# Wide node tables by fp32 products in two row halves of TensorE's array, instead of three bfloat16 products

### What does this kernel compute?

```python
x = _layernorm(x + _L0_gnn_ref(...))           # sum of weighted neighbours, then a 64x64 product
x = _layernorm(x + _L1_gnn_ref(...))           # relu(x[src] + edge_attr), summed, then a 64x64 product
x = _layernorm(x + _L2_gnn_ref(...))           # 32 relations:
    rel_weight = einsum('rb,bio->rio', coeff, basis)
    out[target] += (x[src] @ rel_weight[edge_type])      # then / in_degree
    out = out / in_degree + x @ self_weight + bias
x = _layernorm(x + _L3_gnn_ref(...))           # 16 relations:
    transformed = einsum('nd,rdo->nro', h, weight)
    agg = segment_sum(transformed[src, rel_type] * norm, dst)
    return relu(agg)
```

### Which lines change?

The three-part splitting of features and weights is gone. Features are transposed as they are, in fp32, two neighbouring columns in one 128x128 transpose, so that even columns come to lie in partitions 0 to 63 and odd ones in 64 to 127. Each piece of 512 table columns is then one fp32 product over 64 rows of the array, in the lower or upper half; the pieces of the two columns of a pair alternate. PSUM is used in four pieces of one bank, not two of two banks, and ScalarE copies one bank at a time. Table tiles are four, not three. Groups are of at most four columns (seven groups), not five (six). The self term of layer 2 becomes one fp32 product per column, added in three instructions.

```diff
-    G = 5
-    SIZES = [[5, 5, 5, 5, 3, 2], [2, 3, 5, 5, 5, 5], [2, 3, 5, 5, 5, 5], [5, 5, 5, 5, 3, 2]]
+    G = 4
+    SIZES = [[4, 4, 4, 4, 4, 3, 2], [2, 4, 4, 4, 4, 4, 3], [2, 4, 4, 4, 4, 4, 3], [4, 4, 4, 4, 4, 3, 2]]
-    Y = 3
+    Y = 4
...
-        def y_ps(h):
-            return psB[:, (h % 2) * 2 * BANK:(h % 2 + 1) * 2 * BANK]
+        def y_ps(u):
+            return psB[:, (u % 4) * BANK:(u % 4 + 1) * BANK]
...
+        def pieces(layer, g):
+            quarters = range(WIDE[layer][0] * D // BANK)
+            cols = group(layer - 1, g)
+            together = [range(c, min(c + 2, cols.stop)) for c in range(cols.start, cols.stop, 2)]
+            return [(c, k) for both in together for k in quarters for c in both]
...
# ScalarE
-                    nc.scalar.copy(ytiles[:, n % Y, h * 2 * BANK:(h + 1) * 2 * BANK], y_ps(y)).then_inc(s_yc, 1)
+                    nc.scalar.copy(ytiles[:, n % Y, k * BANK:(k + 1) * BANK], y_ps(y)).then_inc(s_yc, 1)
...
-                    for c in range(start_of(layer, g), start_of(layer, g + 1)):
-                        at = c - start_of(layer, g)
-                        if g and g + 1 < NG and at == SIZES[layer][g] - 1:
+                    todo = pieces(layer + 1, g)
+                    for at, (c, k) in enumerate(todo):
+                        if at == (len(todo) // 2 if g else 2):
+                            root(g + 1)
+                        if g == 0 and at == len(todo) // 2:
+                            copy_aggT(2)
+                        if g and g + 1 < NG and at == 3 * len(todo) // 4:
                             turned(g + 1)
-                        for h in range(halves):
-                            table(c, h)
-                            if at == min(g, 1) and h == 0:
-                                root(g + 1)
-                        if g == 0 and at == 0:
-                            copy_aggT(2)
+                        table(c, k)
...
# TensorE
-            def by_parts(out_ps, hm, hl, w, cols):
-                for n, (x_part, w_part) in enumerate(((hm, w[0]), (hm, w[1]), (hl, w[2]))):
-                    last = nc.tensor.matmul(out_ps, x_part, w_part[:, cols], start=(n == 0), stop=(n == 2))
-                return last
...
+            def side_of(c):
+                return slice(D, P) if c % 2 or c == COLS - 1 else slice(0, D)
...
-                    for k, t in enumerate((part_hm, part_hl)):
-                        for j in range(SIZES[layer][g]):
-                            last = nc.tensor.transpose(turn_parts[:, k, j * P:(j + 1) * P], t[:, j, :],
-                                                       ident_b[:, :])
+                    for at, c in enumerate(range(cols.start, cols.stop, 2)):
+                        c = min(c, COLS - 2)
+                        last = nc.tensor.transpose(turn_pairs[:, at * P:(at + 1) * P],
+                                                   feats[:, c:c + 2, :].rearrange("p c f -> p (c f)"), ident[:, :])
...
+                def table(g, c, k):
+                    pe.wait_ge(s_xT, (layer - 1) * NG + g + 1)
+                    w = rel2_sb if layer == 1 else rel3_sb
+                    y = piece_number(layer + 1, c, k)
+                    if y >= 4:
+                        pe.wait_ge(s_yc, y - 3)
+                    nc.tensor.matmul(y_ps(y), turned_column(c), w[side_of(c), k * BANK:(k + 1) * BANK],
+                                     start=True, stop=True).then_inc(s_y, 1)
...
# VectorE
-            def feature_parts(layer, g):
-                q, n = layer * NG + g, SIZES[layer][g]
-                if q > NG:
-                    v.wait_ge(s_xt, q - NG)
-                link(split_parts(part_hm[:, 0:n, 0:D], part_hm[:, 0:n, D:2 * D], part_hl[:, 0:n, D:2 * D],
-                                 feats[:, group(layer, g), :], cube(ta[:, 0:n * D])))
-                nc.vector.tensor_copy(part_hl[:, 0:n, 0:D], part_hm[:, 0:n, 0:D]).then_inc(s_parts, 1)
```

More of the change, by code:

```diff
@@ L182, in gnn_stack @@
         aggT = aggT_mem[0:D, :]
-        part_hm = sb("part_hm", [P, G, 2 * D], bf16)
-        part_hl = sb("part_hl", [P, G, 2 * D], bf16)
         parts = sb("parts", [P, 2 * NPAD], bf16)
-        hmT, hlT = parts[:, 0:NPAD], parts[:, NPAD:2 * NPAD]
+        featT = parts[:, :].bitcast(fp32)[:, 0:(COLS + 1) // 2 * P]
         table_parts = [m[:, 0:COLS * 3 * D].rearrange("p (c f) -> p c f", f=3 * D)
@@ L220, in gnn_stack @@
         coeffT = sb("coeffT", [NB, R2])
-        rel2, rel3, self3 = ([sb(f"{n}_{part}", [P, w], bf16) for part in ("h", "m", "x")]
-                             for n, w in (("rel2", R2 * D), ("rel3", R3 * D), ("self", D)))
+        rel2_sb = sb("rel2_sb", [P, R2 * D])
         ytiles = sb("ytiles", [P, Y, R2 * D])
         basis_sb = ytiles[0:NB, 0:2, :].rearrange("b a n -> b (a n)")
-        rel2_sb = ytiles[:, 2, :]
         def hot_pair(j):
@@ L272, in gnn_stack @@
         turn_ps = psA[0:D, 2 * BANK:2 * BANK + G * P]
-        turn_parts = psA[:, 2 * BANK:2 * BANK + G * P].bitcast(bf16).rearrange("p (k n) -> p k n", k=2)
+        turn_pairs = psA[:, 3 * BANK:3 * BANK + (G + 1) // 2 * P]
         def lin_ps(q):
             return psA[:, (q % 2) * BANK:(q % 2) * BANK + GW]
-        lin_all = psA[:, 0:COLS * D]
-        def y_ps(h):
-            return psB[:, (h % 2) * 2 * BANK:(h % 2 + 1) * 2 * BANK]
+        def y_ps(u):
+            return psB[:, (u % 4) * BANK:(u % 4 + 1) * BANK]
         def by_slot(tile):
@@ L371, in gnn_stack @@
         s_csum = sem("carry_copied")
-        s_parts = sem("parts_ready")
         s_xt = sem("parts_transposed")
         s_xT = sem("parts_copied")
-        s_wparts = sem("weight_parts_ready")
         s_wt = sem("weights_multiplied")
@@ L386, in gnn_stack, with piece_number, pieces_done @@
         WIDE = {2: (R2, 0), 3: (R3, COLS)}
-        def halves_before(layer, c):
-            return 2 * c if layer == 2 else 2 * COLS + c
+        def pieces(layer, g):
[3 more added lines that the diff above has]
+            return [(c, k) for both in together for k in quarters for c in both]
+        PIECES = {layer: [piece for g in range(NG) for piece in pieces(layer, g)] for layer in (2, 3)}
+        def piece_number(layer, c, k):
+            return (len(PIECES[2]) if layer == 3 else 0) + PIECES[layer].index((c, k))
+        def pieces_done(layer):
+            return sum(len(PIECES[l]) for l in range(2, layer + 1))
         def trips(eng, body):
@@ L495, in store_table @@
                 for c in range(COLS):
-                    sp.wait_ge(s_yc, halves_before(layer, c + 1))
+                    sp.wait_ge(s_yc, piece_number(layer, c, rel * D // BANK - 1) + 1)
                     y = (before + c) % Y
@@ L739, in turned, with table @@
                 def turned(g):
[L740 to L749, removed]
+                    cols = group(layer, g)
+                    act.wait_ge(s_xt, (layer - 1) * NG + g + 1)
+                    full = cols.stop // 2 * P
+                    n = full - cols.start // 2 * P
+                    copied = nc.scalar.copy(featT[:, cols.start // 2 * P:full], turn_pairs[:, 0:n])
+                    if cols.stop % 2:
+                        nc.scalar.copy(featT[D:P, full:full + P], turn_pairs[D:P, n:n + P]).then_inc(s_xT, 1)
+                    else:
+                        copied.then_inc(s_xT, 1)
+                def table(c, k):
+                    n = WIDE[layer + 1][1] + c
+                    if n >= Y and k == 0:
                         act.wait_ge(s_yst[n % Y], 16 * stored(n, n % Y))
-                    y = halves_before(layer + 1, c) + h
+                    y = piece_number(layer + 1, c, k)
                     act.wait_ge(s_y, y + 1)
-                    nc.scalar.copy(ytiles[:, n % Y, h * 2 * BANK:(h + 1) * 2 * BANK], y_ps(y)).then_inc(s_yc, 1)
+                    nc.scalar.copy(ytiles[:, n % Y, k * BANK:(k + 1) * BANK], y_ps(y)).then_inc(s_yc, 1)
                 def copy_aggT(g):
@@ L780, in nodes @@
                 copy_aggT(1)
-                halves = WIDE[layer + 1][0] * D // (2 * BANK)
                 for g in range(NG):
@@ L978, in beside_rel, with self_ps, turned_column @@
                     multiply_rel(layer, *nxt, q)
+            def side_of(c):
+                return slice(D, P) if c % 2 or c == COLS - 1 else slice(0, D)
+            def self_ps(c):
+                at = c // 2 * D + (2 * BANK if side_of(c).start else 0)
+                return psA[:, at:at + D]
+            def turned_column(c):
+                return featT[side_of(c), c // 2 * P:(c // 2 + 1) * P]
             def nodes(layer):
@@ L982, in nodes @@
                     pe.wait_ge(s_put, ALL_PICKS[2] * PICKED_CHUNKS)
-                    for c in range(COLS):
-                        last = by_parts(lin_all[:, c * D:(c + 1) * D], hmT[:, c * P:(c + 1) * P],
-                                        hlT[:, c * P:(c + 1) * P], self3, slice(0, D))
+                    for c in [*range(0, COLS - 1, 2), *range(1, COLS - 1, 2), COLS - 1]:
```

(69 more changed lines are left out.)

### What did one profiled run look like?

The page is one execution under the profiler, slowest core; times in us unless marked ns, Lnnn a source line. Parts: engine busy times, 40 slices in busy tenths (PEclk is TensorE's granted clock), DMA queues, the critical chain, the costliest instruction groups (busy, mean ns, idle before and its releaser), DMA issues. The chain is left out here.

```text
span 3221.2 us, 65027 instructions
## 1 busy us (share of the span) xinstructions
PE 2713.4 (84%) x23054; PEld 2109.2 (65%) x23067; DVE 2254.0 (70%) x4379; ACT 743.0 (23%) x1495; POOL 2235.3 (69%) x2347
## 2 busy tenths in 40 slices
PE   7599999995589999996879999999956988889892
PEld 6488888884578878883446665666624666666661
DVE  7777776775566666664467777777755888888885
ACT  1111111111133233223522222222232221222211
POOL 0777777775777777774277777777745777777775
PEclk9999999996799999997989999999978999999996
DMA  3222222222334433434622222222233222222222
GB/s 63 56 64 63 66 70 63 64 63 56 81 101 108 113 101 101 119 103 142 237 55 64 54 64 54 64 63 55 64 121 107 65 61 58 64 64 64 58 60 58
DMA packets 127505, 253.66 MB, mean 79 GB/s; under 512 B 60966, under 2 KB 60966, under 8 KB 124086
## 3 DMA queue, kind: packets, MB, share of 16 engines
q1 hardware_dynamic: 49430, 173.89, 15.1%
q0 software_dynamic: 74784, 76.73, 13.3%
q10 hardware_dynamic: 3229, 2.23, 0.4%
HBM read 107.38 MB, written 144.78 MB: 78 GB/s over the span
## 5 line engine op out<-in xcount | busy, mean ns | idle before, releaser
L556 POOL DMA_INDIRECT got<-table,idx x2237 | 2134.4, 954 | 892.6 <-issue 676.8
L939 PE MATMUL psA<-hist_mem,ytiles 128*128 128x256 bf16 (+1 forms) x7623 | 788.8, 263 | 9.7 <-DVE ytiles L1362 9.7
L939 PEld LDWEIGHTS psA<-hist_mem,ytiles 128*128 128x128 bf16 x7623 | 676.2, 99 | 96.6 <-DVE ytiles L1362 10.0
L846 PE MATMUL psB<-hist_mem,ytiles 128*128 128x256 bf16 (+1 forms) x5544 | 558.2, 263 | 76.1 <-ACT got L658 75.6
L846 PE MATMUL psB<-parts,ytiles 128*128 128x256 bf16 (+1 forms) x5544 | 556.2, 262 | 44.5 <-ACT got L658 31.0
L846 PEld LDWEIGHTS psB<-hist_mem,ytiles 128*128 128x128 bf16 x5544 | 486.9, 98 | 140.5 <-issue 60.1
L846 PEld LDWEIGHTS psB<-parts,ytiles 128*128 128x128 bf16 x5544 | 485.7, 98 | 108.0 <-issue 36.3
L1297 DVE TENSOR_TENSOR_SCAN msgT<-psB,msgT 128x368 f32<-128x368 f32 x544 | 471.1, 909 | 4.7
L1369 DVE COPY_PREDICATED psB<-rel_bits,psB 128x64 f32<-128x64 int32 (+3 forms) x922 | 320.3, 350 | 95.5 <-DVE psB L1369 17.1
L959 PE MATMUL psB<-attr_mem,picked_T 128*128 128x512 f32 x724 | 345.9, 600 | 16.9 <-ACT got L647 15.5
L719 ACT COPY run<-msgT 128x1472 f32<-128x1472 f32 x136 | 193.1, 1420 | 211.3 <-DVE msgT L1297 211.3
(11 more groups left out here) (206 smaller groups left out, 2258.3 us busy)
## 6 DMA issues: line engine op xcount, KB each, us to landing
running_sums<-run SPq DMA_DIRECT2D x136, 736.0 KB
got<-table,idx POOLq DMA_INDIRECT x2237
table<-ytiles SPq DMA_DIRECT2D x25, 1024.0 KB, 4.2
attr_mem<-in_edge_attr_dram SPq DMA_DIRECT2D x68, 368.0 KB
table<-ytiles SPq DMA_DIRECT2D x25, 512.0 KB, 2.7
ends_sum<-running_sums,end_i POOLq DMA_INDIRECT x100, 2.5
edge_w<-in_edge_weight_dram SPq DMA_DIRECT2D x4, 195.5 KB, 4.4
rows<-in_edge_type_dram SPq DMA_DIRECT2D x4, 195.5 KB, 6.5
```

The source lines that it names most:

```text
L556: nc.gpsimd.indirect_dma_start(out=got[b][:, s * D:(s + 1) * D], out_offset=None, in_=tables[layer], in_offset=bass.IndirectOffsetOnAxis(a ...
L846: last = nc.tensor.matmul(folded(j)[:, i, 0:w, :], hot_pair(j)[:, i, c, :], table_parts[layer][:, FOLD * c:FOLD * c + w, k * D:(k + 1) * D ...
L939: last = nc.tensor.matmul(rel_fold[:, s, 0:w, :], hot_pair(q)[:, s, c, :], table_parts[layer][:, FOLD * c:FOLD * c + w, k * D:(k + 1) * D] ...
```

### How fast was the old version?

| | before |
|---|---|
| median time (3 runs) | 3224.08 us |
| profiled execution, its own time / its span | 3223.03 us / 3221.2 us |
| busy PE / VectorE / ScalarE / GpSimd | 2713.4 / 2254.0 / 743.0 / 2235.3 us |
| GpSimd edge gathers (line 556) | 2237 of 954 ns, 2134.4 us |
| ScalarE copies PSUM to table tile (line 753) | 75, of 992 to 1045 ns, from 1496.4 to 2434.5 us |
| table stores, 1024 KB (25) / 512 KB (25) | 4.2 / 2.7 us from issue to landing |
| node part of layer 1 / of layer 2, about | 1474 to 1585 us / 2362 to 2439 us |

### What did the forecast say?

The prediction took the landing of the last table store in layers 1 and 2 as the bound, with ScalarE's copies then setting layer 1's pace; savings of 15 and 17 us sum to 32, giving 3192 us, range 3180 to 3209.

### What happened to the run time?

Faster: a run takes 1.1% less time than it did.

The changed kernel takes 3187.0 us in the median of 4 runs (3185.5 to 3191.5), beside 3224.6 us of the kernel before (4 runs): 37.6 us less, a ratio of 0.9888 with a 95% interval of 0.9871 to 0.9905. The profiled execution took 3185.9 us by its own time, its span is 3184.1 us.

The account below looks back on a forecast made before the run.

Parts of the forecast that it names:

- The gather waits for the last store, so what is saved before the landing comes off the end: Ends of layers 1 and 2: GpSimd's gather waits for the last table store, so everything saved before it shortens the kernel.
- A piece of 512 is one fp32 product, at most 0.47 us: Table writing: each 512-column piece is one fp32 product on TensorE, at most 0.47 us, from four taking 1.88 us.
- the sum: Both table stages together: 15 us saved in layer 1's table plus 17 in layer 2's, 32 us, so about 3192 us.
- ScalarE then sets the pace, the stores come next: Layer 1's table: 100 ScalarE copies of 0.58 us take 50 to 58 us, plus about 9 for roots and transposed features.
- The 65 us put down for the stores: Layer 1's table: storing 26 MB, with transfers already at 380 GB/s, needs at least some 65 us.
- Stage 1 was forecast 15 us shorter: Layer 1's table: the last store lands at about 1570 us, 15 us earlier.
- Stage 2 ends about 17 us earlier, held up by the splitting and the copy of the parts: Layer 2's table: with 50 copies of 0.58 us and no splitting, ScalarE should end about 17 us earlier than 2435 us.
- The worst case of the prediction: Layer 1's table: half-clock fp32 products, about 0.9 us each, make 100 pieces 90 us; with stores stalling, near 3236 us.

### Why the time came down, and which step of the prediction failed

The measured 37.6 us come for the main part from the two stages in which the wide tables are written: stage 1 went from 106.5 to 90.2 us and stage 2 from 71.8 to 58.0, together 30.2 us. The main cause that the runs isolate is that TensorE no longer waits for VectorE's splitting of the features: with that splitting and its wait put back alone, the kernel took 3211.7 us, 24.7 more than the 3187.0 of the changed kernel (stage 1 +8.4 us, stage 2 +17.8). With the same splitting done by VectorE behind the signal, nobody waiting for it, the kernel took 3187.9 us. A smaller cause is the change of products in stage 1: with three bfloat16 products in place of one fp32 product it took 3194.2 us, 7.2 more, all in stage 1 (+7.7 us, stage 2 -0.7).

The gain also hangs on how the products are laid out. With pieces of two PSUM banks in two buffers, as before the change, nothing of it was left: 3223.2 us. That run also put two products of the same half one behind the other, and its clock in stage 2 was low, so it doesn't show what the finer buffers are worth alone. These amounts are each measured from the changed kernel; together they are more than the 37.6 us, so they can't be added up as shares. No run took the splitting out of the kernel before, and none put back three table tiles or groups of five columns: what these two are worth stays open.

- **"The gather waits for the last store, so what is saved before the landing comes off the end": right.** GpSimd's first edge gather followed the landing in both stages, and the edge parts of layers 2 and 3 kept their length (782.1 and 782.3 us in layer 2).
- **"A piece of 512 is one fp32 product, at most 0.47 us": wrong, and this is the step that failed.** It read a row that counts four records as four products. A product of 512 columns leaves two records: the page of the kernel before counts 724 + 332 = 1056 of them on that line (below), and the program has 33 x 5 x 2 + 33 x 6 = 528 products there. One product alone takes 0.86 us at the upper clock level, four times the 0.215 us of a bfloat16 one. The Trainium skill, "FP8 and Floating Point Precision" (TensorE Precision Notes), gives true fp32 as four passes through the array; the trace agrees. Three bfloat16 products cost 0.645 us, so the fp32 product by itself is dearer than what it replaces.

```profile
L959 PE MATMUL psB<-attr_mem,picked_T 128*128 128x512 f32 x724 | 345.9, 600 | 16.9 <-ACT got L647 15.5
...
L959 PE MATMUL psA<-attr_mem,picked_T 128*128 128x512 f32 x332 | 160.0, 604 | 12.7 <-ACT got L647 11.4
```

- **Why the sum held nevertheless: by luck.** The prediction didn't count on the two halves of the array running side by side. Neighbouring pieces of two columns go to the lower and the upper 64 rows and run side by side, so a pair takes 0.86 us and a piece 0.43. With the pieces ordered column by column, so that neighbours use the same half, stage 1 took 116.4 us, 10 more than before the change, and the kernel 3216.5 us; near half of what stage 1 lost there, some 12 us by an estimate from TensorE's records, is the clock, which stayed at its lower level until 1515 us. The Trainium skill, "TensorEngine Tiling (Array Packing)" (Key Properties), states that different tiles can load weights and multiply in parallel; the trace agrees, with two weight loads every 0.43 us where one half alone had one.
- **"ScalarE then sets the pace, the stores come next": nearly right.** Its copies follow each other every 0.49 us, just under the forecast 0.50 to 0.58, but the stores bound it as much: 98% busy DMA engines at 400 GB/s in the middle of stage 1 and 12.5 us of waits for tiles over both stages. The 65 us put down for the stores were too few for the rate named: 26.2 MB at 380 GB/s take 69 us, and from the first store's issue at 1492.1 us to the gather at 1562.4 us it was 70.3. Stage 1 was forecast 15 us shorter and is 16.4. That the prediction took the copies' size as given left out a condition: with copies of two banks and two buffers, stage 1 took 104.6 us and the kernel 3223.2, as a buffer is then filled and emptied by turns.
- **"Stage 2 ends about 17 us earlier, held up by the splitting and the copy of the parts": right in kind for the splitting, 13.8 us in size; TensorE's products, named with them, were not part of it, and the copy of the parts was not tested by itself.** With bfloat16 products put back, stage 2 took 57.3 us. Left out was the clock. With the splitting waited for, TensorE stood 2.4 to 3.0 us before a group and its granted clock was 0.67 to 0.82 for 20 us in the second half of the stage. With a few unused products added in that pause the clock stayed at 1.00 and stage 2 took 64.1 us in place of 75.8. So about 12 us of the splitting's cost there are the clock and about 6 the delay. In the kernel before, the clock of that stage came near 1.00 some 30 us after its start at 2367.2 us (below), in the changed kernel after 20 us.

```profile
2387.00:2397.00 10.00, 5.51 (x21) 2.40 (x20) 5.14 (x12) 2.22 (x3) 7.75 (x8) 0.67 0.40 130
2397.00:2407.00 10.00, 8.15 (x40) 3.33 (x40) 5.56 (x14) 6.55 (x8) 1.96 (x2) 0.91 0.63 236
```

- **Left out of the sum: the splitting of the weights in layer 1.** Its edge part became 3.3 us shorter. In the kernel before (timeline), gathers that take 0.94 us took up to 1.68 while VectorE split the weights; six of them were longer by 3.2 us together, and none of these stretches is in the changed kernel at that place:

```profile
821.99 1.18 POOL L556 DMA_INDIRECT got<-table,idx  x1 [0.31 <-issue]
822.37 0.68 DVE L1228 CAST rel_h<-ytiles 128x1024 bf16<-128x1024 f32 x1
823.08 1.23 DVE L1229 TENSOR_TENSOR ends_sum<-ytiles,rel_h 128x1024 f32<-128x1024 f32 x1
823.47 1.68 POOL L556 DMA_INDIRECT got<-table,idx  x1 [0.30 <-issue]
824.34 0.69 DVE L1230 CAST rel_m<-ends_sum 128x1024 bf16<-128x1024 f32 x1
```

The other differences, 3.0 us in layer 0 and 0.8 in layer 3, are hardly more than what runs of the same code differ by: the edge part of layer 0 took 675.1 to 678.6 us in the seven kernels that have it unchanged, and 679.2 before. What of them the change made stays open. Of the sum, the two stages gave 30.2 us where 32 were forecast; that the whole came out above 32 is due to the edge parts, which the sum didn't have.

The worst case of the prediction, fp32 products of about 0.9 us each, names the right price for a wrong reason (a low clock): it is the price of a product at the full clock without its neighbour in the other half. A clock that stays low did show, but only with the pieces ordered column by column (0.50 to 0.51 from 1485 to 1515 us); in the changed kernel it was 1.00 from 1492 us on.

### What carries over to other kernels?

A product over 64 rows, written in two halves of the array, paid here only while neighbours in program order alternated between the halves and each had its own PSUM bank with a free one behind it: the kernel lost 29.5 us without the alternating order (part of it by the clock) and 36.2 with two-bank pieces that halve the alternation too, while going back to bfloat16 products lost 7.2. Before a splitting or cast is moved off an engine, see who waits for it: the same five instructions per group cost 24.7 us when TensorE waited for them and 0.9 us when it didn't. When counting products from a profile's row, divide the records by what the program issues.

### What did the runs show that was not expected?

- One fp32 product of 512 columns leaves two records 0.43 us apart at the upper clock level (2.4 GHz); bfloat16 ones follow each other every 0.215 us with one record each. Two fp32 products in different halves of the rows take 0.86 us together.
- Added work made a stage shorter: 24 unused products (four for each of six groups) brought stage 2 from 75.8 to 64.1 us, as TensorE's clock stayed at its upper level. Where it fell, TensorE had stood 2.4 to 3.0 us before each group.
- Six of GpSimd's gathers, of 0.94 us elsewhere, stretched, four of them to 1.65 to 1.68 us, while VectorE cast or subtracted tiles of 1024 columns in SBUF. Four of the six ended 0.12 us after the end of a cast (at 823.17 us after 823.05, at 825.15 after 825.03), the other two 0.36 us after that of a bfloat16 copy. The Trainium skill, "GPSIMD Engine Reference" (Key points), says that GpSimd shares its SBUF interfaces with VectorE and collides with instructions in a two-port mode or with two SBUF inputs; the trace agrees that the two engines collide. The ends point to the casts and copies rather than the subtractions, which have two SBUF inputs, but no run had one without the other.
